# Residual stream kept in the output tensor, final norm added to it by accumulating DMAs

### What is the reference?

```python
def block(x):                       # x: (8, 2048, 2048) f32, one batch element per core
    x = x + layernorm(attn(layernorm(x)))   # FFT-normalised q, kv; cumsum over time; W_o
    h = relu(layernorm(x) @ ternary(W_fc).T) ** 2       # (2048, 8192)
    f = (h * rsqrt(mean(h * h) + eps)) @ ternary(W_proj).T
    return x + layernorm(f)         # per row: x + (f - mean) / sqrt(var + eps)
```

### Which lines change?

- SyncE stores x2 straight to the output tensor; the scratch tensor for x2 is gone.
- In the fourth quarter x2 is not loaded again and VectorE's final addition is gone. When parts 0 to 2 and part 3 of a tile are normalised, GpSimd begins a DMA that adds the buffer to the output in HBM (`accum_op=ALU.add`). For the last tile it is two: parts 0 to 2, then part 3.
- The three pairs of buffers (f and x2, 1 MB each) become six f buffers in the same places.
- The f loads go from GpSimd's queue to SyncE's, each behind the h load of the same visit; four are issued ahead, and a buffer is loaded again when the accumulating DMA that read it has landed.

```diff
+NF = 6
-    x2_scr = nc.dram_tensor("x2_scr", [SEQ, D], F32, kind="Internal").ap()
...
-        fin_f = [regA[:, 32 * KB:40 * KB], regA[:, 48 * KB:56 * KB], mf(0, 2048)]
-        fin_x = [regA[:, 40 * KB:48 * KB], regA[:, 56 * KB:64 * KB], mf(8, 2048)]
+        fin_f = [regA[:, (32 + 8 * i) * KB:(40 + 8 * i) * KB] for i in range(4)] + [mf(0, 2048), mf(8, 2048)]
...
# VectorE
-                ve.wait_ge(s_fl[k % 3], 2 * DMA * (k // 3 + 1))
-                ff, fx = fin_f[k % 3], fin_x[k % 3]
+                ve.wait_ge(s_fl[k % NF], DMA * (k // NF + 1))
+                ff = fin_f[k % NF]
                 ve.tensor_scalar(ff[:, 0:3 * T], ff[:, 0:3 * T], rs_f, bi_f, op0=ALU.mult,
                                  op1=ALU.add).then_inc(s_f02, 1)
-                ve.wait_ge(s_f02, k + 1)
-                if k < 15:
-                    ve.wait_ge(s_f3, k + 1)
-                    ve.tensor_tensor(fx, fx, ff, op=ALU.add).then_inc(s_o, 1)
-                    continue
...
# GpSimd
-            stores_done(gp, s_fs, 48)
+            for i in range(2):
+                gp.wait_ge(s_x2s[i], DMA * 8)
             for k in range(16):
                 t = tile_of(48 + k)
-                if k == 0:
-                    gp.wait_ge(s_pf, 48)
-                elif k == 2:
-                    gp.wait_ge(s_to, NFC + 48)
-                    gp.wait_ge(s_fb, 48)
-                elif k >= 3:
-                    gp.wait_ge(s_out[k % 3], DMA * (k // 3))
-                gp.dma_start(out=fin_f[k % 3][:, 0:3 * T], in_=f_scr[t].rearrange("p q d -> p (q d)")
-                             ).then_inc(s_fl[k % 3], DMA)
-                gp.dma_start(out=fin_x[k % 3], in_=x2_scr[t * P:(t + 1) * P, :]).then_inc(s_fl[k % 3], DMA)
+                gp.wait_ge(s_f02, k + 1)
+                if k == 15:
+                    gp.dma_start(out=out[t * P:(t + 1) * P, 0:3 * T], in_=fin_f[k % NF][:, 0:3 * T],
+                                 accum_op=ALU.add).then_inc(s_out[k % NF], DMA)
+                gp.wait_ge(s_f3, k + 1)
+                a = 3 * T if k == 15 else 0
+                gp.dma_start(out=out[t * P:(t + 1) * P, a:D], in_=fin_f[k % NF][:, a:D],
+                             accum_op=ALU.add).then_inc(s_out[k % NF], DMA)
...
# SyncE
-                sp.dma_start(out=x2_scr[t * P:(t + 1) * P, :], in_=x2t[t % 2]).then_inc(s_x2s[t % 2], DMA)
+                sp.dma_start(out=out[t * P:(t + 1) * P, :], in_=x2t[t % 2]).then_inc(s_x2s[t % 2], DMA)
...
+            def f_load(k):
+
+                if k == 0:
+                    stores_done(sp, s_fs, 48)
+                if k == 4:
+                    sp.wait_ge(s_to, NFC + 48)
+                    sp.wait_ge(s_fb, 48)
+                if k >= NF:
+                    sp.wait_ge(s_out[k % NF], DMA * (k // NF))
+                sp.dma_start(out=fin_f[k % NF][:, 0:3 * T], in_=f_scr[tile_of(48 + k)].rearrange("p q d -> p (q d)")
+                             ).then_inc(s_fl[k % NF], DMA)
+
             h_load(50)
             h_load(51)
+            for k in range(4):
+                f_load(k)
             for v in range(48, 64):
                 if v + 4 < 64:
                     h_load(v + 4)
-                k, t = v - 48, tile_of(v)
-                if k < 15:
-                    sp.wait_ge(s_o, k + 1)
-                    sp.dma_start(out=out[t * P:(t + 1) * P, :], in_=fin_x[k % 3]).then_inc(s_out[k % 3], DMA)
-                    continue
...
+                if v - 44 < 16:
+                    f_load(v - 44)
```

More of the change, by code:

```diff
@@ L271, in build_nc @@
         s_r2, s_r1 = sem("h4_sums_paired"), sem("h4_sums_added")
-        s_fl = [sem(f"f_loaded{i}") for i in range(3)]
+        s_fl = [sem(f"f_loaded{i}") for i in range(NF)]
         s_fm, s_fn, s_fln, s_fr = sem("fin_meanvar"), sem("fin_negmean"), sem("fin_ln"), sem("fin_rstd")
-        s_fbi, s_f3, s_f02, s_o = sem("fin_bias"), sem("fin_part3"), sem("fin_part02"), sem("out_made")
-        s_out = [sem(f"out_stored{i}") for i in range(3)]
+        s_fbi, s_f3, s_f02 = sem("fin_bias"), sem("fin_part3"), sem("fin_part02")
+        s_out = [sem(f"out_added{i}") for i in range(NF)]
         def sb(name, shape, dt):
@@ L1082, in scalar_program @@
                     se.wait_ge(s_fbi, k + 1)
-                    se.wait_ge(s_fl[k % 3], 2 * DMA * (k // 3 + 1))
-                    se.activation(fin_f[k % 3][:, 3 * T:4 * T], bank(fbank(v)), AF.Identity,
+                    se.wait_ge(s_fl[k % NF], DMA * (k // NF + 1))
+                    se.activation(fin_f[k % NF][:, 3 * T:4 * T], bank(fbank(v)), AF.Identity,
                                   bias=bi_f, scale=rs_f).then_inc(s_f3, 1)
@@ L1113, in gpsimd_program @@
                 gp.dma_start(out=traw[i % 3], in_=src).then_inc(s_tl[i % 3], DMA)
-            stores_done(gp, s_fs, 48)
+            for i in range(2):
+                gp.wait_ge(s_x2s[i], DMA * 8)
             for k in range(16):
                 t = tile_of(48 + k)
-                if k == 0:
-                    gp.wait_ge(s_pf, 48)
-                elif k == 2:
-                    gp.wait_ge(s_to, NFC + 48)
-                    gp.wait_ge(s_fb, 48)
-                elif k >= 3:
-                    gp.wait_ge(s_out[k % 3], DMA * (k // 3))
-                gp.dma_start(out=fin_f[k % 3][:, 0:3 * T], in_=f_scr[t].rearrange("p q d -> p (q d)")
-                             ).then_inc(s_fl[k % 3], DMA)
-                gp.dma_start(out=fin_x[k % 3], in_=x2_scr[t * P:(t + 1) * P, :]).then_inc(s_fl[k % 3], DMA)
+                gp.wait_ge(s_f02, k + 1)
[6 more added lines that the diff above has]
+                             accum_op=ALU.add).then_inc(s_out[k % NF], DMA)
+            for i in range(NF):
+                gp.wait_ge(s_out[i], DMA * (len(range(i, 16, NF)) + (i == 15 % NF)))
         def sync_program(sp):
@@ L1224, in sync_program @@
                     h_load(v + 4)
-                k, t = v - 48, tile_of(v)
-                if k < 15:
-                    sp.wait_ge(s_o, k + 1)
-                    sp.dma_start(out=out[t * P:(t + 1) * P, :], in_=fin_x[k % 3]).then_inc(s_out[k % 3], DMA)
-                    continue
[L1230 to L1236, removed]
+                if v - 44 < 16:
+                    f_load(v - 44)
+            for i in range(NF):
+                sp.wait_ge(s_out[i], DMA * (len(range(i, 16, NF)) + (i == 15 % NF)))
         block = es.enter_context(nc.Block())
```

### What does the profiler show before the change?

One profiled execution on the slowest core, in us unless ns is written; L12 is line 12 of the kernel. 1 busy time (PEld: TensorE's weight loads), 2 busy tenths in 40 slices (PEclk: granted clock), 3 DMA queues, 4 the chain that ended last, 5 costly groups with the idle time before them and its releaser, 6 DMA issues.

```text
span 2647.9 us, 37119 instructions; the slowest of 8 cores (2634.1 to 2647.9 us)
## 1 busy us (share of the span) xinstructions
PE 2556.1 (97%) x12576; PEld 1200.4 (45%) x12576; DVE 1918.3 (72%) x2212; ACT 1189.8 (45%) x1325; POOL 115.0 (4%) x212
## 2 busy tenths in 40 slices
PE   5789999999999999999999999999998999999997
PEld 3344444444444444444444444444444444444443
DVE  4756666665585777777777777778698879975574
ACT  4754444433555444444554444434344445432221
POOL 1000000000000000000000000000000000000000
PEclk9999999999999999999999999999999999999999
DMA  9414666145453555655655655677655765766998
GB/s 230 123 16 71 101 102 101 27 156 147 135 163 92 87 81 80 90 83 79 94 79 88 87 80 89 99 202 212 187 155 171 223 179 155 222 203 218 327 328 314
DMA packets 134440, 375.90 MB, mean 142 GB/s; under 512 B 8816, under 2 KB 82928, under 8 KB 116208
## 3 DMA queue, kind: packets, MB, share of 16 engines
q1 hardware_dynamic: 102256, 251.88, 32.9%
q0 software_dynamic: 32000, 121.65, 26.5%
HBM read 377.69 MB, written 88.08 MB: 176 GB/s over the span
## 4 chain that ended last, share of the span: by engine, by line
PE 80%; DMA 9%; DVE 5%; issue 3%; ACT 2%; POOL 0%; DVEq 0%; ACTq 0%; SPq 0%; POOLq 0%
PE pall L540 33%; PE pall L570 20%; PE pall L469 16%; PE pall L521 8%; DMA regM<-x_scr 3%; DVE regM L842 2%; DMA out<-regM 2%; DMA regM<-h_scr 2%; DMA regA<-x_scr 1%; PE pall L432 1%; DVE gs L694 1%; DMA out<-regA 1%; ACT regA L919 1%; PE pall L498 1%; PE pall L505 1%
## 5 line engine op out<-in xcount | busy, mean ns | idle before, releaser
L540 PE MATMUL pall<-regB,regM 128*128 128x512 bf16 x4096 | 894.3, 379 | 0.0
L540 PEld LDWEIGHTS pall<-regB,regM 128*128 128x128 bf16 x4096 | 400.7, 98 | 469.2
L469 PE MATMUL pall<-regA,regM 128*128 128x512 bf16 x2048 | 469.8, 384 | 13.9 <-ACT regA L919 13.8
L694 DVE TENSOR_REDUCE gs<-regM 128x128 f32<-128x2048 bf16 (+1 forms) x128 | 466.5, 3645 | 0.1
L570 PE MATMUL pall<-regA,regM 128*128 128x512 bf16 x2048 | 443.9, 379 | 4.3 <-DMA regM<-h_scr 3.3
L1043 ACT ACTIVATE regM<-pall 128x512 bf16<-128x512 f32 x256 | 152.6, 597 | 434.8 <-PE pall L540 431.8
L570 PE MATMUL pall<-regB,regM 128*128 128x512 bf16 x1536 | 335.4, 381 | 6.8 <-DMA regM<-h_scr 6.8
L469 PEld LDWEIGHTS pall<-regA,regM 128*128 128x128 bf16 x2048 | 200.8, 99 | 247.0 <-issue 26.7
L570 PEld LDWEIGHTS pall<-regA,regM 128*128 128x128 bf16 x2048 | 200.1, 98 | 245.0 <-issue 6.2
L991 ACT ACTIVATE regM<-regM 128x2048 bf16<-128x2048 bf16 x128 | 244.2, 1908 | 71.5 <-DVE regB L734 25.9
L806 DVE TENSOR_TENSOR regM<-regM 128x512 bf16<-128x512 bf16 x256 | 108.0, 422 | 196.5 <-ACT regM L1043 196.1
(11 more groups left out here) (104 smaller groups left out, 1861.4 us busy)
## 6 DMA issues: line engine op xcount, KB each, us to landing
regM<-h_scr SPq DMA_DIRECT2D x49, 2048.0 KB, 10.3
regM<-wfc POOLq DMA_DIRECT2D x64, 512.0 KB, 6.3
regM<-wproj POOLq DMA_DIRECT2D x64, 512.0 KB, 7.4
h_scr<-regM SPq DMA_DIRECT2D x31, 1024.0 KB, 11.0
regB<-x_in SPq DMA_DIRECT2D x16, 1024.0 KB, 8.7
regM<-x_in SPq DMA_DIRECT2D x16, 1024.0 KB, 8.4
x_scr<-regM SPq DMA_DIRECT2D x16, 1024.0 KB, 5.5
regA<-h_scr SPq DMA_DIRECT2D x8, 2048.0 KB, 23.7
```

The lines of the kernel that those rows point to most:

```text
L469: h = pe.matmul(bank(tt), wf[p % 2][:, k, tt * P:(tt + 1) * P], x1T[:, g, k, :], start=(k == 0), stop=(k == 15))
L540: h = pe.matmul(bank((n + 4) % 6), tern[m % 3][:, k, :], x3T[:, k, g * T:(g + 1) * T], start=(k == 0), stop=(k == 15))
L694: ve.tensor_reduce(gs[i % 2][:, 0:w], traw[i % 3].rearrange("p (j n) -> p n j", n=w), axis=AX.X, op=ALU.add, apply_absolute_value=True).th ...
```

### How long did it take before?

| | |
|---|---|
| time, median of 3 runs | 2651.73 us (2650.13 to 3151.45) |
| profiled execution, its own time | 2649.41 us |
| its span, slowest core (7) | 2647.9 us |
| spans of the 8 cores | 2634.1 to 2647.9 us |
| TensorE busy over the span | 2556.1 us, 97% |
| last visits, 2420 to 2648 us, DMA | 322 GB/s mean, 73.48 MB |
| wait of GpSimd's loads for the output stores, 2420 to 2648 us | 143.0 + 56.7 us |

### What did the forecast say?

TensorE, ending at 2632.1 us, was taken as the bound; statistics and scaling led to about 2635.5, then 3.3 to 6.5 us of accumulation and some 2 us gave 2641 to 2644. Predicted: 2645 us, range 2638 to 2665.

### Faster or slower?

New time over old: 1.0102, so slower.

| | before | after |
|---|---|---|
| time, median | 2651.73 us (3 runs, 2650.13 to 2652.11) | 2679.42 us (4 runs, 2673.84 to 2681.42) |
| ratio | | 1.0102, 95% interval 1.0086 to 1.0118 |
| profiled execution, slowest core | 2647.9 us (core 7) | 2672.3 us (core 5) |
| TensorE's first matmul of the fourth quarter | 2409.80 us | 2410.66 us |
| TensorE's last matmul ends | 2632.1 us | 2656.9 us |

The kernel became 1% slower. In some executions the cores of one die ran at a lower clock, and medians and ratios here leave those out; in others two cores alone lost some 28 us at a lower clock early in the program, the kernel before included, and where that touched every run of a trial, the ends of its other cores are given.

The account below looks back on a forecast made before the run.

Parts of the forecast that it names:

- late h loads: Fourth quarter: h loads could be late behind the f loads, but with four h buffers under 2 us was expected.
- TensorE would still end at 2632.1 us: End of the last matmul: claimed unchanged by the change, so little more than the 15.8 us tail could be won.
- The accumulation's price: Last quarter's DMA: no row priced it; if like the replaced load and store, 4.7 us of idle shares would be filled.
- The sum: Tail after 2632.1 us: 2.3 us to the bias, 1.1 scaling, 3.3 to 6.5 last accumulation, some 2 start and landing.
- The way to slower that was named: Accumulations at a third of the plain rate or less, queued beside h loads, drain near 2700 us; over 2% slower 0.07.
- The tail: From TensorE's end to the span's end at 2641 to 2644 us: 9 to 12 us, where it was 15.8 us.
- the bounds of 3.3 and 6.5: Last accumulating DMA, 768 KB and 256 KB: 3.3 us at 321 GB/s, 6.5 us at half that rate.

### Why was the prediction wrong?

The measured time is 2679.4 us, outside the predicted 2638 to 2665 us around 2645.

**The main cause, and the step that failed: late h loads were expected to cost under 2 us, and they cost 24 us.** The prediction held that TensorE would still end at 2632.1 us, and counted on four h buffers to cover for f loads on the same queue. In the last quarter the DMA engines are full, and the change issues each tile's f four tiles ahead, on SyncE's queue, in front of h loads that TensorE needs sooner; the accumulations have GpSimd's queue to themselves. TensorE then stood 13.7 us for h and 3.0 us for a sum that was late because ScalarE had waited 23.7 us for h; after those stops its matmuls ran in part at the lower of the two clock levels, 1.2 GHz (mean granted clock 0.83 from 2620 to 2640 us), and lost 7 us more. Its last matmul ended at 2656.9 us in place of 2632.1. That the order does it was shown by the change with f issued two tiles ahead into four buffers, where SyncE waited nearly as long between its loads (83.6 us on one core, against 94.4) and as many accumulations ran beside h: 2653.25 us, with at most 2.0 us of TensorE's waits for h left on any core. Moving the f loads to GpSimd's queue instead gave 2653.1 us and no wait for h. In both, what is late is f or the accumulation, and TensorE waits for neither; the tail pays part of it.

**The accumulations beside h are the other condition.** With plain stores in place of the accumulations and the order of the change kept, TensorE never waited, the engines were 0.52 busy from 2542 to 2640 us, and the ratio to the kernel before was 1.000. Full engines alone are not enough: with a store and a load in place of each accumulation, the loads held back by two spare buffers, the engines were 0.99 busy, SyncE's queue got 15.8 MB from 2443 to 2523 us in place of 12.5, and TensorE never waited either.

**The accumulation's price was bounded rightly.** The sum went by an accumulation that uses the engines "like the load and the store that it replaces", and 6.8 us per tile of 1.05 MB against 6.4 us is near that. The way to slower that was named, accumulations at a third of the plain rate, did not come: alone they ran at 194 GB/s, 0.6 of the 319 of loads. Its other half, h loads queued up beside them, did. The prediction counted total bytes only. Per tile, h and f need 2.88 MB, 9.0 us at 319 GB/s, and with the accumulation 15.8 us, more than TensorE's 13.8. The kernel before was over too (4.98 MB at 326 GB/s, 15.3 us), but its three buffer pairs held the loads of f and x2 back (143.0 + 56.7 us of waits for output stores), and the lack fell on VectorE (58.4 us of waits for those loads), not on TensorE. The prediction did not ask on whom a lack of DMA time falls once that brake is gone.

The Trainium skill says (Collectives: The Full Stack, "The bandwidth ceiling: the fold count and why AG ≠ RS ≠ AR") that a reduce-scatter between cores is slower than a gather because its add needs two source reads, measured there at a factor of 1.93. For the local accumulation here the trace has a like size: 5.4 us alone and 6.8 us beside h and f, against 3.3 us for a plain pass of the same bytes at 319 GB/s, are factors of 1.6 and 2.1. That two reads are the reason is shown by no run here.

**The tail was also forecast too short: 9 to 12 us, and it is 15.4 us.** VectorE was on time as forecast, 3.7 us from TensorE's end to scaled parts (3.4 in the sum). The last 1.05 MB then moved at 192 to 197 GB/s, 5.4 us, within the bounds of 3.3 and 6.5. But its start and landing took some 2.5 and 0.8 us (engines full from about 2663 us, last bytes near 2668.5, landing seen at 2669.3), where the sum had 2 us that came from no row, and the program ended 3.0 us after its last DMA had landed, for which nothing had been allowed. With the f loads moved to GpSimd's queue TensorE ended at 2631.5 us on one core and the core still at 2651.5: 20 us of tail with the DMA engines full until 2645 us. So even with h on time the change was no faster than the kernel before: the best-measured case, f two tiles ahead into four buffers, has a ratio of 1.0023 (1.0011 to 1.0034).

Not settled: whether a plain load and store of 6.4 us in the accumulation's place, not held back by a buffer, would have stalled TensorE as much, or whether an accumulation is worse for h than its 6.8 us say. The load into spare buffers was paced by them (2650.8 us); a store and a copy from HBM to HBM, not paced, was dearer (8 to 10 us per pair, 2695 to 2700 us).

### What carries over to other kernels?

Where the DMA engines are full, as here, more buffers and earlier loads need be no gain: they chose who waited. So issue first what the bounding engine reads, and load the rest as late as its reader allows. An accumulating DMA spares an engine's addition and a buffer, but here it used about as much DMA time as the load and the store. Before a brake such as a short buffer ring is removed, look for what it was holding back, and from whom.

### What did the runs show that was not expected?

- Two busy queues shared the DMA engines by packets, not by bytes. From 2460 to 2470 us of the kernel after, with f moving on SyncE's queue, and from 2470 to 2480 us, with h:

```profile
q0 software_dynamic: 162, 1.19, 62.2%
q1 hardware_dynamic: 159, 0.99, 39.8%
...
q1 hardware_dynamic: 100, 1.64, 64.4%
q0 software_dynamic: 98, 0.68, 34.3%
```

  Packets are nearly equal in number (162 and 159, 98 and 100), and their sizes differ: 0.99 MB in 159 packets is one row of f each, 6 KB; 1.64 MB in 100 is one row of h each, 16 KB. So f beside an accumulation gets 0.99 MB in 10 us, and one f load of 0.79 MB holds the queue for some 8 us, not the 2.5 us that its bytes are at 319 GB/s. Two f loads too many ahead of h are then some 16 us, an estimate from these rows that is near the 13.7 us of waits. The Trainium skill has the rule (DMA: Bandwidth & Descriptors, "Queues, rings and completion order"): each DMA engine goes round the queues that have work, packet by packet. The equal counts agree with it.
- An accumulation with the engines to itself was slower than a plain load. Queues of the kernel after from 2664 to 2668 us, in its tail:

```profile
q0 software_dynamic: 199, 0.78, 99.6%
```

  0.78 MB in 4 us are 194 GB/s, against 319 for loads: 5.4 us for 1.05 MB alone, 6.8 us beside h and f. With plain stores in place of the accumulations the last 1.05 MB moved within 3 us (core 6, 2637 to 2640 us).
- A copy from HBM to HBM on GpSimd's queue, paired with a store, cost 8 to 10 us per pair where the bytes at 319 GB/s would be 6.4 us.
- The program's end waited when GpSimd's DMAs were the last. SyncE's waits from 2600 us in the kernel after, for the last accumulations and then for the end of the program:

```profile
SPq L1231 <- DMA out<-regA: 71.9, 4, 31.6
SPq L230 <- PEq L230: 3.0, 1, 3.0
```

  The second was 3.0 us with plain stores from GpSimd too, 4.7 us with the f loads on GpSimd's queue as well, and 0.2 us in the kernel before, whose last stores SyncE began. Why is not shown.
